# First chunk's weight halves over three tiles of the Wo stage, and the second chunk's work in another order

## The edit

In the Wo stage, the high and low halves of chunk 0's seven weights were made as 2 at the end of tile 5 and 5 at the end of tile 6; now 3 at the end of tile 5, one before and one after the normalisation of tile 6, and 2 at its end. At tile 7, the two splits of the token sums on ScalarE come after the normalisation and after the second deviation, and VectorE's first of them moves behind `zn`. For step 1, the lists of ScalarE, VectorE and GpSimd are written out: `keep_m2(1)` stands right behind `gate1(0)` on ScalarE, with chunk 1's copies mixed into the end of step 0; `part_u(1)` stands right behind `up2(0)` on VectorE (with a wait, as `up2` reads `u`); `combine(1, 0)` and `combine(1, 1)` stand ahead of `gated2(0)` on GpSimd. No operation is added or dropped.

```diff
--- before.py
+++ after.py
@@ -1377,6 +1377,9 @@
                 for c in range(CHUNKS):
                     down(i, c)
 
+
+        CHUNK0_DONE = 7
+
         def split(c, j):
 
             w = width(c)
@@ -1493,17 +1496,25 @@
                 if i > 1:
                     copy_out(i - 2)
                 complete = i > 1 and i % 2 == 1
-                if complete:
+                if complete and i != CHUNK0_DONE:
                     x_high(i // 2 - 1, 0)
+                if i == CHUNK0_DONE - 1:
+                    high(0, 3)
                 spread(i)
                 normalise(i)
-                if complete:
+                if i == CHUNK0_DONE - 1:
+                    high(0, 4)
+                if i == CHUNK0_DONE:
+                    x_high(i // 2 - 1, 0)
+                elif complete:
                     x_high(i // 2 - 1, 1)
                 if i == NT - 1:
                     keep_m2(0)
                 deviation(i)
-                if i in (5, 6):
-                    for j in ((0, 1), range(2, N_PROD))[i - 5]:
+                if i == CHUNK0_DONE:
+                    x_high(i // 2 - 1, 1)
+                if i in (CHUNK0_DONE - 2, CHUNK0_DONE - 1):
+                    for j in ((0, 1, 2), (5, 6))[i - CHUNK0_DONE + 2]:
                         high(0, j)
             keep_m1(0)
             copy_out(NT - 2)
@@ -1512,9 +1523,22 @@
             x_high(UT - 1, 1)
             gate2(0)
             gate1(0)
+            keep_m2(1)
+            high(1, 0)
             high1(0)
+            high(1, 1)
             high2(0)
-            for e in range(1, N_E):
+            keep_m1(1)
+            high(1, 2)
+            high(1, 3)
+            high(1, 4)
+            gate2(1)
+            high(1, 5)
+            gate1(1)
+            high(1, 6)
+            high1(1)
+            high2(1)
+            for e in range(2, N_E):
                 c, b = divmod(e, 2)
                 ahead = (lambda j: high(c + 1, j)) if b and c + 1 < CHUNKS else (lambda j: None)
                 last = e == N_E - 1
@@ -1604,6 +1628,7 @@
             def part_u(e):
                 dve.wait_ge(mm, N_PROD * e + 2)
                 dve.wait_ge(m2_ok, e + 1)
+                wait(dve, t_ok, e)
                 nc.vector.tensor_tensor(u[:], bank(e, 1), m2[:], ALU.subtract).then_inc(u_ok, 1)
 
             def part_w(e, step):
@@ -1712,11 +1737,15 @@
                 dve.wait_ge(rs_ok, 2 * i + 2)
                 nc.vector.scalar_tensor_tensor(nb[:], mv[:, 0, 0:1], -1.0, rs[:, 0:1], ALU.mult, ALU.mult)\
                     .then_inc(nb_ok, 1)
-                if i > 1 and i % 2 == 1:
+                if i > 1 and i % 2 == 1 and i != CHUNK0_DONE:
                     x_low(i // 2 - 1)
+                if i == CHUNK0_DONE - 1:
+                    low(0, 3)
                 dve.wait_ge(y_out, i + 1)
                 dve.wait_ge(x_in[k], (i // 2 + 1) * 16)
                 nc.vector.tensor_tensor(x1[:, k, :], x1[:, k, :], xin[:, k, :], ALU.add).then_inc(x1_ok, 1)
+                if i == CHUNK0_DONE - 1:
+                    low(0, 4)
                 dve.wait_ge(x1_ok, i + 1)
                 statistics(i, 1, x1[:, k, :])
                 dve.wait_ge(std2_ok, i + 1)
@@ -1725,6 +1754,8 @@
                 wait(dve, zt_mm, i - 1)
                 nc.vector.tensor_scalar(zn[:, k, :], x1[:, k, :], mv[:, 1, 0:1], rs[:, 1:2], ALU.subtract, ALU.mult)\
                     .then_inc(zn_ok, 1)
+                if i == CHUNK0_DONE:
+                    x_low(i // 2 - 1)
                 if i > 1 and i % 2 == 1:
                     x_low(i // 2 - 1, 1)
                 if i == 2:
@@ -1745,9 +1776,10 @@
                 elif i == 5:
                     low(0, 0)
                     low(0, 1)
+                    low(0, 2)
                 elif i == 6:
-                    for j in range(2, N_PROD):
-                        low(0, j)
+                    low(0, 5)
+                    low(0, 6)
             part_u(0)
             unpack(1, 0)
             unpack(1, 1)
@@ -1769,10 +1801,25 @@
             scaled(1, 3)
             gated1(0)
             up2(0)
+            part_u(1)
             low1(0)
+            low(1, 0)
             low2(0)
-
-            for e in range(1, N_E):
+            low(1, 1)
+            low(1, 2)
+            part_w(1, 0)
+            low(1, 3)
+            part_w(1, 1)
+            low(1, 4)
+            part_w(1, 2)
+            low(1, 5)
+            gated1(1)
+            low(1, 6)
+            up2(1)
+            low1(1)
+            low2(1)
+
+            for e in range(2, N_E):
                 c, b = divmod(e, 2)
                 first = b == 0 and c + 1 < CHUNKS
                 second = b == 1
@@ -1892,11 +1939,13 @@
                     for q in ((0, 1), (2, 3, 4))[p]:
                         combine(0, q)
             part_v(0)
+            combine(1, 0)
+            combine(1, 1)
             gated2(0)
             for e in range(1, N_E):
                 c, b = divmod(e, 2)
                 ahead = c + 1 < CHUNKS
-                if ahead and b == 1:
+                if ahead and b == 1 and e > 1:
                     combine(c + 1, 0)
                     combine(c + 1, 1)
                 part_v(e)
```

## The computation

```python
x = x + layernorm(attention(layernorm(x), Wq, Wk, Wv, Wo))
z = layernorm(x)
Wg, Wu, Wd = (dequantize(q, scale, zero) for gate, up, down)   # (nibble - zero) * scale
g, u = z @ Wg.T, z @ Wu.T                                      # 2752 inner columns
x = x + layernorm((silu(g) * u) @ Wd.T)
```

## Where the time went without the edit

| | before |
|---|---|
| median of 3 runs | 2374.14 us (2373.55 to 2374.57) |
| the profiled execution, its own time | 2373.75 us |
| its span | 2372.0 us |
| TensorE busy (PE) | 2271.4 us, 96% |
| VectorE busy (DVE) | 1356.7 us, 57% |
| ScalarE busy (ACT) | 854.0 us, 36% |
| GpSimd busy (POOL) | 637.9 us, 27% |
| granted TensorE clock, mean | 0.988 |

### Profiler output for the unedited kernel

The page is one execution under the profiler, slowest core; times in us unless marked ns, Lnnn a source line. Parts: engine busy times, 40 slices in busy tenths (PEclk is TensorE's granted clock), DMA queues, the critical chain, the costliest instruction groups (busy, mean ns, idle before and its releaser), DMA issues.

```text
span 2372.0 us, 48066 instructions
## 1 busy us (share of the span) xinstructions
PE 2271.4 (96%) x20312; PEld 1248.7 (53%) x20405; DVE 1356.7 (57%) x2076; ACT 854.0 (36%) x1370; POOL 637.9 (27%) x489
## 2 busy tenths in 40 slices
PE   6899989999999999999899999999999989999998
PEld 4445557777777764444344444444444434344443
DVE  6644466667777643878766666666666768100100
ACT  3311136677777773334333333333233312000000
POOL 2533332222223221342324334333333200100000
PEclk9999989999999999999999999999999999999999
DMA  4423131211211202223332331322322496614111
GB/s 169 139 90 101 37 122 30 55 47 38 55 46 39 55 13 90 80 81 98 80 80 57 86 81 54 89 75 59 81 69 61 120 235 177 223 36 133 36 36 36
DMA packets 118984, 195.01 MB, mean 82 GB/s; under 512 B 16240, under 2 KB 83568, under 8 KB 115696
## 3 DMA queue, kind: packets, MB, share of 16 engines
q1 hardware_dynamic: 118768, 191.91, 28.5%
HBM read 141.30 MB, written 50.05 MB: 81 GB/s over the span
## 4 chain that ended last, share of the span: by engine, by line
PE 46%; DVE 2%; SPq 2%; DMA 1%; issue 1%; ACT 0%; DVEq 0%; ACTq 0%
PE d_ps L1309 32%; PE d_ps L1336 14%; DVE wos L1666 1%; DVE region L1676 1%; SPq L1199 1%; DMA d_zn<-in_down_sz 1%; SPq L1190 0%; DMA held<-h_rows 0%; DMA h_rows<-d_xin 0%; DVE wos L1653 0%; DVE wos L1650 0%; PE d_ps L1341 0%; SPq L1177 0%; SPq L1201 0%; PE d_ps L1344 0%
## 5 line engine op out<-in xcount | busy, mean ns | idle before, releaser
L167 DVE TENSOR_REDUCE mpart<-b_m 128x4 f32<-128x512 f32 x528 | 328.3, 686 | 165.8 <-PE b_m L154 165.8
L1309 PE MATMUL d_ps<-region,d_wc 128*128 128x512 f16 x1848 | 403.3, 380 | 8.3 <-ACT wos L1442 6.6
L1309 PE MATMUL d_ps<-region,held 128*128 128x512 f16 (+1 forms) x1848 | 382.6, 379 | 0.0
L856 ACT ACTIVATE region<-b_st,k_score 128x512 f32<-128x512 f32 x576 | 350.5, 697 | 87.4 <-PE b_st L800 86.6
L1309 PEld LDWEIGHTS d_ps<-region,d_wc 128*128 128x128 f16 x1848 | 181.0, 98 | 228.2 <-issue 12.8
L1309 PEld LDWEIGHTS d_ps<-region,held 128*128 128x128 f16 (+1 forms) x1848 | 173.8, 99 | 207.0 <-issue 0.4
L819 PE MATMUL b_av<-region,held 128*32 128x128 f32 x4608 | 233.7, 275 | 0.0
L819 PE MATMUL b_av<-region,b_ones 128*32 128x128 f32 x4608 | 231.4, 273 | 0.0
L660 PE MATMUL a_pr<-region 128*128 128x512 f16 x960 | 217.8, 381 | 0.6 <-ACT held L562 0.6
L1687 DVE BATCH_NORM_STATS2 d_o_st<-d_ps 128x6 f32<-128x512 f32 x32 | 20.7, 690 | 311.1 <-PE d_ps L1344 311.1
L962 POOL TENSOR_SCALAR_AFFINE_SELECT region<-region 128x512 f32<-128x512 f32 x128 | 80.7, 636 | 404.1 <-ACT region L856 404.1
(11 more groups left out here) (224 smaller groups left out, 2971.4 us busy)
## 6 DMA issues: line engine op xcount, KB each, us to landing
early<-q_rows SPq DMA_DIRECT2D x48, 256.0 KB, 4.4
h_rows<-d_xin SPq DMA_DIRECT2D x42, 256.0 KB, 2.6
h_rows<-d_x SPq DMA_DIRECT2D x42, 256.0 KB, 3.0
wos<-in_gu_sz SPq DMA_DIRECT2D x40, 256.0 KB, 6.7
d_zn<-in_gu_sz SPq DMA_DIRECT2D x40, 256.0 KB, 6.8
early<-in_x SPq DMA_DIRECT2D x16, 512.0 KB, 6.1
q_rows<-wos SPq DMA_DIRECT2D x64, 128.0 KB
d_xin<-in_x SPq DMA_DIRECT2D x16, 512.0 KB, 4.0
```

The lines of the kernel that those rows point to most:

```text
L167: nc.vector.tensor_reduce(K.mpart[:, :, l, s - base(l)], bank.rearrange("p (h c) -> p h c", h=GQ), AX.X, ALU.max)\
L856: nc.scalar.activation(p32[:, G % RING, :], ST[G % ST_RING][:], ACT.Exp, scale=K.k_score[:, place_of(u)[1] // 2:place_of(u)[1] // 2 + 1]). ...
L1309: last = nc.tensor.matmul(bank(e, j)[p:p + w, :], wc[c % 2][:, j, a, k, 0:w], K.X[:, 4 * b:4 * b + 4, FACTOR[j], x, k, :], start=(j in OPE ...
```

## Forecast, written ahead of the run

The prediction took TensorE, 96% busy, to bound the kernel. Its terms, 5.4 us in step 1 and net 4.9 us in the Wo stage, made 10.3 us off 2374.1, about 2364 us, range 2360.5 to 2369.5.

## Timing with the edit

The kernel needs nearly the same time, 0.36% less.

| | before | after |
|---|---|---|
| median of 6 runs | 2373.85 us (2371.77 to 2377.77) | 2364.18 us (2362.67 to 2368.51) |
| ratio to before | | 0.9964, 95% interval 0.9954 to 0.9974 |
| the profiled execution, its own time | 2373.75 us | 2368.51 us |
| its span | 2372.0 us | 2366.8 us |

The change made the kernel 0.36% faster; the medians are 9.7 us apart. The profiled executions are only 5.2 us apart. The one of after is the slowest of its six, and it was late before the changed code began: VectorE's first statistics of the Wo stage start at 925.08 us in the trace of before and at 929.81 us in that of after.

A forecast was written before the change was run, and what follows sets the result against it.

The forecast's parts named there:

- The step 1 term: At product 3 of step 1, TensorE's stop for ScalarE's `keep_m2(1)` goes; the full 5.4 us is gained.
- part_u(1) still comes before product 4: In step 1, VectorE's `part_u(1)`, now behind `up2(0)`, is still done before TensorE's product 4; no separate size given.
- The earlier sums let chunk 1's halves keep ahead of step 2: Before step 2, GpSimd's earlier sums let chunk 1's halves keep about a product ahead.
- The Wo term: In the Wo stage, the 5.5 us stop at tile 9 closes, tile 6's 0.9 us stop grows about 0.6; net about 4.9 us.
- the root is no longer held, another 2.7 us: At tile 7, VectorE no longer waits for the root that stood behind `x_high` on ScalarE; worth 2.7 us.
- The stop closes: TensorE's 5.5 us stop at tile 9, for tile 7's normalisation, goes, as VectorE's side gains 6.7 us.
- The gain should reach the end: Behind both stops TensorE runs on without such stops to the down stage, so the whole 10.3 us shows in the time.

## Looking back

### Why the prediction was right, and where its two terms were not

The forecast was 2364 us, from two closed stops of TensorE: 5.4 us in step 1 of the gate and up products and a net 4.9 us in the Wo stage. The kernel took 2364.18 us. The sum held, but its two terms were off in opposite directions: the traces give 6.7 us and 3.2 us. That it came within 0.2 us is luck, as the two errors, +1.3 and -1.7 us, nearly cancel. These sizes come from the traces; the run times agree with them but are too wide to show the split: with the edits of step 1 alone the ratio is worth 6.9 us (3.6 to 10.0), with those of the Wo stage alone 4.5 us (2.4 to 6.4).

**The main cause.** Step 1. Before, TensorE stopped for 5.39 us at product 3 of step 1, waiting for ScalarE's copy of the first product, and the 48 matmuls behind the stop took 12.48 us instead of 10.52. With all of the edits to step 1's lists and nothing else, the steps 1 to 3 took 55.2 us in place of 61.9 and the kernel 2366.86 us (ratio 0.9971, 0.9958 to 0.9985).

**The step 1 term, 5.4 us, was too small: 6.7 us.** The stop was taken for its own length. The trace shows a second cost. The granted clock and TensorE's work in two stretches of 4 us behind the stop (columns: the stretch and its length, busy us and instructions of PE, PEld, DVE, ACT and POOL, then the granted clock, DMA share and GB/s), before:

```profile
1141.00:1145.00 4.00, 3.94 (x10) 1.46 (x11) 3.94 (x5) 1.59 (x3) 2.20 (x2) 0.50 0.39 131
1145.00:1149.00 4.00, 4.00 (x20) 1.76 (x18) 2.38 (x3) 0.63 (x1) 3.31 (x3) 0.99 0.00 0
```

and in the same place after:

```profile
1141.00:1145.00 4.00, 3.88 (x18) 1.78 (x19) 4.00 (x5) 2.24 (x4) 2.68 (x3) 1.00 0.07 23
1145.00:1149.00 4.00, 4.00 (x20) 1.86 (x19) 4.00 (x5) 0.63 (x1) 2.48 (x2) 1.00 0.35 115
```

A granted clock of 0.50 is the lower of the two levels, 1.2 GHz: 10 matmuls in 4 us, where 20 go through at 2.4 GHz. That is the 12.48 - 10.52 = 2.0 us. With a new stop of 0.44 us taken off, 5.4 + 2.0 - 0.4 = 7.0 us, against 6.7 measured. The Trainium skill, "TensorE: Matmul & The Clock Gate", section "HAM oscillation — how this bites in real kernels", says of a kernel whose TensorE waits long between its groups of matmuls that it is throttled again and starts the next group cold; this trace agrees, with 0.50 behind the stop of 5.39 us.

**"part_u(1) still comes before product 4": right, and needed.** With ScalarE's copy moved alone, the stop moved to product 4, 4.47 us long, waiting for VectorE's `part_u(1)`, and the kernel was no faster (ratio 1.0001, 0.9992 to 1.0010).

**"The earlier sums let chunk 1's halves keep ahead of step 2": step 2 did run on, but the lead of the halves is not what it hung on.** With the copy and `part_u(1)` both moved, and nothing else, step 1 ran without a stop, and step 2 stopped for 2.47 us at its own copy, because ScalarE's list for step 1 ended too late; the ratio was 0.9986. With GpSimd's first two sums moved as well, that copy came only 0.2 us earlier, counted from the start of step 1, and the stop was 1.67 us; the interleaved order of copies and halves on ScalarE and VectorE brought the copy 1.6 us further forward and closed the stop. In both traces the 36 matmuls of step 2 before the stop, which read chunk 1's halves, ran without one: what was short was ScalarE's time to the copy, not the weights. The sums were not without effect: of the 3.5 us that steps 1 to 3 still lacked they won 1.9, mostly because the clock stayed up behind the stop (1.00, against 0.69 before the sums were moved). That is one trace of each kernel, and the run times (ratio 0.9972 with the sums, 0.9971 with all of the step 1 edits) do not show what the interleaved order adds.

**The Wo term, net 4.9 us, was too large: 3.2 us in the changed kernel's trace, 4.3 us in the trace of the kernel with the edits of the Wo stage alone.** The step that failed is "the root is no longer held, another 2.7 us". The idle time did go (2.69 to 0.27 us), but it was paid back: the split of the token sums that VectorE used to do while it waited for the normalisation moved behind `zn`, and VectorE then idled 1.27 us at the normalisation. With chunk 0's halves spread and tile 7 left as it was, tile 8's statistics followed tile 7's by 13.91 us, against 14.00 with the edits, and the stretch from the first statistics to step 1 took the same 200.4 us. Only the halves counted: they brought the start of tile 7's statistics 2.9 us forward, measured from tile 5's (30.8 us before, 27.9 after; the forecast said some 4).

**"The stop closes" was true of tile 9, not of the stage.** TensorE no longer stopped there, but stopped 2.5 us at tile 8 (0.9 before, forecast 1.5, which is what the trace with the edits of the Wo stage alone has) and 1.0 us at tile 10, and its stop at the turn of tile 14 grew from 1.3 to 2.7 us. That last stop waits for VectorE's `zn` of tile 14, which began 3.2 us earlier than with an unchanged Wo stage, counted from the first statistics (176.0 us against 179.2); the whole stretch to step 1 became 3.2 us shorter as well. What the stage gained is what VectorE gained.

**"The gain should reach the end": right.** The medians are 9.7 us apart, where the two stretches give 6.7 + 3.2 = 9.9 us; from the first product of step 4 to the end the trace took 1182.4 us before and 1181.4 us after.

### What to carry to other kernels

Before a stop is credited with its length, look at the granted clock behind it, and ask what the engine needs next: closing one late release can move the stop to the following one, in the same step or the next. Where a second engine paces a stage, count what that engine's own list gets shorter by; removing a wait from it brought nothing here, as the work that it did inside that wait was moved out to stand elsewhere. When two parts of a change add up to a right total, time each part alone, and read its own stretch in the trace, before believing the split.

### What the runs showed of the hardware

The clock's fall was not in proportion to the stop. Behind stops of 5.39 to 5.48 us the next matmuls were slow in every trace here: at tile 9, 24 matmuls took 6.78 to 8.28 us instead of 5.34. Of two stops of nearly equal length in the trace of after, that of 2.54 us at tile 8 was followed by full speed (24 matmuls in 5.35 us), and that of 2.68 us at the turn of tile 14 by a granted clock of 0.54 over 3.4 us, the eight turns taking 1.98 us instead of 1.11 and the next 48 matmuls 11.16 instead of 10.52. The length of the stop does not sort them: with chunk 0's halves spread alone, a stop of 2.60 us at that same turn was followed by a clock of 1.00 (eight turns in 1.22 us, 48 matmuls in 10.52), while with ScalarE's copy and `part_u(1)` moved alone, one of 2.47 us in step 2 was followed by 0.69 over 3.1 us and 0.81 over the next 4. What set them apart these runs do not tell.

VectorE's addition of x to a tile (128 x 1024, two inputs) took 1.22 us where GpSimd was idle (tile 6 of after) and 2.26 us where its first 1.2 us overlapped with GpSimd's five sums (tile 7). The Trainium skill, "GPSIMD Engine Reference", section "Specifications", says that the two engines share their way into SBUF and contend when VectorE reads two inputs from it; the two rows agree. So where GpSimd's sums stand in time also changes how long VectorE's operations take, and a forecast from such lists has to count it.
